# Layer 2's attention: the router's scatters sent four at a time, behind the value products of their slot

## The chip, the cores and the metric

The program runs on one core of a Trainium2 chip. Its time is the device time of one execution in microseconds (us); several runs are made and their median is compared. The core's engines work side by side, each on its own queue in order: TensorE (PE in the rows; PEld is its weight load), VectorE (DVE), ScalarE (ACT), GpSimd (POOL) and SyncE (SP), which only sends DMAs. They wait for each other by semaphores.

## What is computed

The reference is a stack of four layers on x of 128 sequences by 64 tokens by 128 channels, each with an attention to a context and a feed-forward part. The change lies where layer 2's attention runs, whose loop also does the routing for layer 2's mixture of experts:

```python
x = x + jnp.tanh(g_xattn[2]) * _L2_xattn_ref(_layernorm(x), ctx, ctx, mask, w_q, ..., b_o)   # 16 heads of 8
x = x + jnp.tanh(g_ffn[2]) * _L2_ffn_ref(_layernorm(x), gamma, beta, router_w, W1, W2)
...
# in _L2_ffn_ref: 8 experts, the best 2 of each token
logits = jnp.einsum('btd,ed->bte', xn, router_w)
probs = jax.nn.softmax(logits / TEMP, axis=-1)
w, idx = jax.lax.top_k(probs, K)
```

## The kernel before

The 8192 tokens are 64 tiles of 128, in 16 groups of G = 4. `cross_attention` handles one tile in a slot n; i = n // 4 is the group and s = n % 4 the slot in it. Every engine has its own `slot(n, i, s)`, and `over_tiles` writes them out one after another, for 64 tiles and 28 slots more (LAG = 7 groups), in which the router's later steps for the last groups run. No scheduler reorders anything: what stands in the code is the order in the engine's queue.

In each slot TensorE makes the scores of tile n + 1, then turns (transposes) the probabilities of tile n. Around that it has one larger piece: `make_k` and the value products of the group before, tiles 2 and 3, in slot 0; `make_q` in slot 1; `make_v` and the value products of tiles 0 and 1 in slot 2; the output projection in slot 3. The value products, `values(pair)` (L2509), are 64 small matrix products, and the last of them raises `pv_done` by one: it stands at 2i after slot 0 of group i and at 2i + 1 after slot 2. VectorE subtracts the row maximum in every slot (`shift`, L2649 and L2652), for which the next scores wait, and normalizes the value products in slots 1 and 3 (L2659, L2662).

Two small results come from GpSimd and are needed by VectorE soon after. `l_rstd` (L204, L206; slot 1) is used for the layer norm of group i + 2 in slot 2 (L212). `l_roots` (L2111; slot 3, one operation over 12 columns) is used for the router's norm in slot 0 of the next group (`l_gain`, L2230, then L2233 and L2238).

The routing of layer 2 is the class `PickTwo`. For a chunk of 8 tiles VectorE chooses two experts per token and computes the row each token goes to (steps `choose_first` in odd groups, `choose_second` and `place_chosen` in even ones, `weigh_chosen` in odd ones). GpSimd then sends, from group 7 on, two scatters for each tile: indirect DMAs (L2120) that write 128 rows of 512 bytes to DRAM, 128 of them in all. GpSimd also sends one gather per slot (L1973) for the results of layer 1's experts, for the group four ahead, so up to group 11. The names in the rows: `l_r_z` is the router's normalized x, `scratch_l_in` the DRAM array scattered into, `l_rows` the gathered rows.

Of the kernel before, what the change touches and what calls it, by code (L numbers as in the profile page):

```python
# [34 lines left out]
G = 4  # L35
GROUPS = TILES // G
# [3 lines left out]
DMA = 16  # L40
# [15 lines left out]
def reuse(eng, sem, value):  # L56

    if not (isinstance(value, int) and value <= 0):
        eng.wait_ge(sem, value)  # L59
# [121 lines left out]
class LayerNorm:  # L181
# [20 lines left out]
    def pool_rstd(self, pool, i):  # L202
        wait_apart(pool, self.var_done, i * G + G, self.chip.passed["pool"])
        pool.tensor_scalar(self.var_eps[:, :], self.mv[:, :, 1], LN_EPS, None, ALU.add).then_inc(self.eps_added, 1)  # L204
        pool.wait_ge(self.eps_added, i + 1)
        pool.tensor_tensor(self.rstd[:, :], self.var_eps[:, :], self.chip.neg_half[:, :], ALU.pow)\  # L206
            .then_inc(self.rstd_done, 1)
# [33 lines left out]
def constants(chip):  # L241

    nc, dram = chip.nc, chip.dram
    with Phase(chip, "const") as ph:
        loaded, gates, filled = ph.sem("loaded"), ph.sem("gates"), ph.sem("filled")
        g_raw = ph.sb("g_raw", [P, 8])
        with nc.Block() as block:
            @block.sync
            def _(sp):
                sp.dma_start(chip.ident[:, :], dram["ident"]).then_inc(loaded, DMA)  # L250
                sp.dma_start(g_raw[:, 0:4], dram["g_xattn"]).then_inc(loaded, DMA)
                sp.dma_start(g_raw[:, 4:8], dram["g_ffn"]).then_inc(loaded, DMA)
                sp.wait_ge(loaded, 3 * DMA)

            @block.gpsimd
            def _(pool):
                pool.memset(chip.neg_half[:, :], -0.5).then_inc(filled, 1)

            @block.scalar
            def _(act):  # L260
                act.wait_ge(loaded, 3 * DMA)
                act.activation(chip.tanh_g[:, :], g_raw[:, :], ACT.Tanh).then_inc(gates, 1)
# [1740 lines left out]
class NoRoute:  # L2003
# [10 lines left out]
    def pool_setup(self, pool):  # L2014
        pass

    def pool(self, pool, i, s):
        pass

    def tensor(self, pe, i, s, before):  # L2020
# [21 lines left out]
class PickTwo:  # L2042
# [58 lines left out]
        pool.memset(self.power[:, 2, :], 0.5).then_inc(self.filled, 1)  # L2101
        pool.wait_ge(self.filled, 5)

    def pool(self, pool, i, s):
        picks = self.picks
        if s == 3 and 0 <= i - 2 < GROUPS:
            g = i - 2
            pool.wait_ge(self.spread_done, g * 2 + 2)
            reuse(pool, self.z_done, (g - 1) * G)
            reuse(pool, self.gain_done, g - 1)  # L2110
            pool.tensor_tensor(self.roots[:, g % 2], self.spread[:, :, :], self.power[:, :, :], ALU.pow)\  # L2111
                .then_inc(self.roots_done, 1)

        c, part = divmod(i - 7, 2)
        if 0 <= c < self.CHUNKS:
            if part == 0 and s == 0:
                pool.wait_ge(self.routed, c + 1)
            n = c * self.T + part * G + s
            for k in range(picks.K):
                pool.indirect_dma_start(out=picks.rows_in,  # L2120
                                        out_offset=bass.IndirectOffsetOnAxis(ap=picks.slot_in[:, k, n:n + 1], axis=0),
                                        in_=picks.z[:, n, :], in_offset=None).then_inc(picks.scattered, DMA)

    def turned_out(self, pe, i):
        if 0 <= i - 3 < GROUPS:
# [181 lines left out]
def cross_attention(chip, name, gate, mask_of, after, joins, route_of, ahead=None):  # L2307
# [11 lines left out]
    with Phase(chip, name) as ph:  # L2319
# [11 lines left out]
        out = ph.sb("out", [P, 2, G, D])  # L2331
# [8 lines left out]
        p_turned, p_t_done, pv_done = ph.sem("p_turned"), ph.sem("p_t"), ph.sem("pv")  # L2340
# [6 lines left out]
        route = route_of(ph, chip, tail)  # L2347
# [4 lines left out]
        def over_tiles(slot):  # L2352

            for n in range(TILES + route.LAG * G):
                slot(n, n // G, n % G)

        def group(i, do, *more):
            if 0 <= i < GROUPS:
                do(i, *more)
# [5 lines left out]
        with nc.Block() as block:  # L2365
            @block.sync
            def _(sp):
                names = ((wq, "wq"), (wk, "wk"), (wv, "wv"), (wo, "wo"), (bk, "bk"), (bv, "bv"), (bo, "bo"), (bq, "bq"))
                for dst, what in names:
                    sp.dma_start(dst[:, :], dram[f"{name}_{what}"]).then_inc(w_in, DMA)  # L2370
                sp.dma_start(of_head[:, :], dram["of_head"]).then_inc(w_in, DMA)
                mask.load(sp)
                tail.load(sp)
                for i in range(GROUPS):
                    reuse(sp, v_made, i - 1)
                    sp.dma_start(ctx_t[:, i % 2], ctx_t_dram[:, i, :]).then_inc(ctx_in[i % 2], DMA)
                    if i == 1:
                        route.load(sp)
                    if ahead and i == 1:
                        ahead.start(sp)  # L2380

            @block.gpsimd
            def _(pool):
                parts = G * joined.picks.K if joins is not AsItIs else 0

                def gather(i, which):
                    joined.pool_gather(pool, i, range(which * parts // G, (which + 1) * parts // G))

                def slot(n, i, s):
                    group(i + 4, gather, s)  # L2390
                    if s == 0:
                        group(i - 2, lambda g: tail.pool_rstd(pool, g))
                    if s == 1:
                        group(i + 2, lambda g: ln.pool_rstd(pool, g))
                        group(i - 1, lambda g: tail.pool_residual(pool, g, z[:, g % R], proj_out))
                    if s == 2:
                        group(i - 2, lambda g: tail.pool(pool, g))
                    route.pool(pool, i, s)
                for i in range(4):
                    for which in range(G):  # L2400
                        gather(i, which)
                    if i == 0:
                        pool.memset(v_blocks[:, :, :, :, :], 0.0).then_inc(blocks_set, 1)
                        pool.wait_ge(blocks_set, 1)
                        for j2 in range(2):
                            pool.memset(v_blocks[half_rows(j2), :, :, :, 2 * HD + j2], 1.0).then_inc(blocks_set, 1)
                        pool.wait_ge(blocks_set, 3)
                        route.pool_setup(pool)
                    if i < 2:
                        ln.pool_rstd(pool, i)  # L2410
                pool.wait_ge(bias_done, 1)
                over_tiles(slot)

            @block.tensor
# [1184 lines left out]
```

## Time and profile before

| | us |
|---|---|
| median of 3 timed runs | 2786.68 |
| lowest and highest of them | 2780.58, 2786.93 |
| span of the profiled execution | 2897.0 |
| share of the span: TensorE, VectorE, ScalarE, GpSimd busy | 79%, 63%, 41%, 41% |
| mean granted TensorE clock | 0.854 |

The profiled execution is one execution, recorded by the hardware profiler; its own time is its span of 2897.0 us and the little that lies around it, so it took 4% more than the timed ones. Times within it are counted from the span's start. A row of the trace gives the start and the duration of an instruction, or of several alike in a row (x64), and in brackets how long the engine was idle before and what ended that. "issue" means that nothing which the profile shows was waited for.

### The profile page before, as it was taken

What the parts mean: (1) busy time and instruction counts of PE and PEld (TensorE: products, weight loads), DVE (VectorE), ACT (ScalarE), POOL (GpSimd) and SP (SyncE); (2) the same over time, 40 slices, a digit from 0 to 9 for tenths busy, and PEclk for the clock granted to TensorE, in tenths of its full rate; (3) what the DMA queues carried; (4) which work ended last, traced back from release to release, by engine and by line L of the source; (5) the groups of instructions that cost most, each with busy time, mean ns of one, the idle gap of its engine ahead of it and who ended that gap; (6) DMA issues with size and microseconds to landing.
All of it is one profiled execution on the core that took longest, in us unless ns stands there. A gap on an engine that the chain in (4) does not pass through costs nothing. (4 is left out here: it accounts for less than half of the span.)

```text
span 2897.0 us, 59646 instructions
## 1 busy us (share of the span) xinstructions
PE 2275.3 (79%) x20218; PEld 1760.5 (61%) x20218; DVE 1835.0 (63%) x5797; ACT 1197.1 (41%) x2400; POOL 1173.9 (41%) x1364
## 2 busy tenths in 40 slices
PE   4888799687729999995887786089974888879776
PEld 1455522286628888883655554089972665558665
DVE  7688667688746666664885676210014677864588
ACT  1566334244313333333654453034423555655332
POOL 4455268523451111114334444523335555435611
PEclk6788899788759999996997787589995899989898
DMA  7200011332010000003101100122221111100001
GB/s 207 93 19 20 29 44 45 103 108 61 22 55 24 24 24 24 24 16 109 29 25 34 30 27 23 43 64 71 71 80 39 32 35 35 27 2 10 7 26 33
DMA packets 153438, 129.78 MB, mean 45 GB/s; under 512 B 18996, under 2 KB 131390, under 8 KB 152392
## 3 DMA queue, kind: packets, MB, share of 16 engines
q1 hardware_dynamic: 130120, 92.31, 10.7%
q0 software_dynamic: 12288, 25.45, 3.0%
q10 hardware_dynamic: 10752, 8.39, 0.9%
q8 instruction: 164, 2.69, 0.4%
q14 instruction: 114, 0.93, 0.1%
HBM read 79.99 MB, written 46.10 MB: 44 GB/s over the span
## 5 line engine op out<-in xcount | busy, mean ns | idle before, releaser
L1826 PE MATMUL scores<-l1ffn_x_t,l1ffn_w 128*128 128x256 f32 x888 | 230.5, 383 | 0.0
L1791 POOL COPY l1ffn_w<-l_w_ahead 128x1032 f32 x74 | 75.2, 1047 | 347.3 <-DVE l1ffn_hid L1899 339.6
L1914 DVE SCALAR_TENSOR_TENSOR l1ffn_acc<-bank,l1ffn_xs,l1ffn_acc 128x128 f32<-128x128 f32 x518 | 157.9, 347 | 71.5 <-PE bank L1838 66.2
L2649 DVE TENSOR_REDUCE l_top<-scores 128x16 f32<-128x1024 f32 x128 | 155.5, 1215 | 61.3 <-DMA l1mix_ctx<-in_ctx 35.7
L2580 ACT ACTIVATE l_probs_t<-bank 128x512 f32<-128x512 f32 x256 | 140.6, 596 | 124.8 <-PE bank L237 109.0
L1838 PEld LDWEIGHTS bank<-l_w_ahead,l1ffn_hid 128*128 128x128 f32 x1184 | 178.3, 191 | 15.4 <-issue 0.3
L1838 PE MATMUL bank<-l_w_ahead,l1ffn_hid 128*128 x1184 | 179.6, 274 | 0.1
L3038 DVE COPY l2ffn_y<-bank 128x512 f32<-128x512 f32 x34 | 23.5, 692 | 241.8 <-PE bank L2943 241.8
L2509 PE MATMUL bank<-l_v_blocks,l_probs_t 128*64 128x18 f32 x4096 | 155.9, 220 | 21.8 <-issue 20.2
L237 PEld LDWEIGHTS bank<-ident,l_probs 128*128 128x128 f32 x1024 | 135.2, 158 | 59.1 <-issue 44.2
L2509 PEld LDWEIGHTS bank<-l_v_blocks,l_probs_t 128*64 128x64 f32 x4096 | 144.6, 150 | 37.9 <-issue 35.1
L2652 DVE TENSOR_TENSOR l_probs<-scores,l_top 128x1024 f32<-128x1024 f32 x128 | 156.8, 1225 | 13.4 <-DVE l_top L2649 0.5
L237 PE MATMUL bank<-ident,l_probs 128*128 128x128 f32 x1024 | 157.8, 302 | 8.5 <-issue 4.1
L1826 PEld LDWEIGHTS scores<-l1ffn_x_t,l1ffn_w 128*128 128x128 f32 x888 | 153.5, 193 | 13.1 <-issue 0.2
L1940 POOL DMA_INDIRECT l_gathered<-scratch_l_out,l_slot x128 | 126.1, 986 | 85.4 <-DVE x_all L1953 39.6
L2910 POOL COPY l2ffn_w_now<-l_w_ahead 128x512 f32 x136 | 83.6, 615 | 187.0 <-PE scores L2933 179.6
L1878 ACT ACTIVATE l1ffn_act<-scores,l1ffn_w 128x256 f32<-128x256 f32 x222 | 104.0, 468 | 125.2 <-PE scores L1826 125.2
L2933 PE MATMUL scores<-l2ffn_x_t,l2ffn_w_now 128*128 128x128 f32 x1088 | 145.0, 277 | 0.9 <-ACT l2ffn_x_t L2965 0.9
L2120 POOL DMA_INDIRECT scratch_l_in<-l_r_z,l_r_slot_in x128 | 130.2, 1017 | 37.1 <-issue 37.1
L2943 PE MATMUL bank<-l_w_ahead,l2ffn_hid_t 128*128 x1088 | 143.6, 275 | 0.0
L2933 PEld LDWEIGHTS scores<-l2ffn_x_t,l2ffn_w_now 128*128 128x128 f32 x1088 | 133.7, 194 | 1.3 <-ACT l2ffn_x_t L2965 1.3
L2943 PEld LDWEIGHTS bank<-l_w_ahead,l2ffn_hid_t 128*128 128x128 f32 x1088 | 132.3, 192 | 0.1
(497 smaller groups left out, 5848.3 us busy)
## 6 DMA issues: line engine op xcount, KB each, us to landing
l2ffn_xs<-scratch_l_in SPq DMA_DIRECT2D x136, 64.0 KB, 1.8
scratch_l_out<-l2ffn_y SPq DMA_DIRECT2D x34, 256.0 KB, 2.3
x_all<-scratch_x SPq DMA_DIRECT2D x32, 256.0 KB, 4.2
l_ctx_t<-in_ctx_t SPq DMA_DIRECT2D x32, 256.0 KB
l_w_ahead<-in_l_w SPq DMA_DIRECT2D x3, 2048.0 KB, 15.1
l1ffn_xs<-scratch_l_in SPq DMA_DIRECT2D x37, 136.0 KB, 2.2
scratch_l_out<-l1ffn_acc SPq DMA_DIRECT2D x37, 128.0 KB, 1.8
x_all<-in_x SPq DMA_DIRECT2D x16, 256.0 KB, 5.7
```

The costliest lines, as they stand in the source:

```text
L237: done = pe.transpose(bank[:, t * P:(t + 1) * P], src, ident[:, :])
L1826: mm = pe.matmul(bank[1 + m % HB][:, part * TP:(part + 1) * TP], w13[:, j % WR, k, c:c + P], x_t[:, j % 2], start=True, stop=True)
L1838: mm = pe.matmul(bank[5 + m // 2 % 2][:, c:c + D], hid[:, m % HK, t * P:(t + 1) * P], w2[:, bass.ds(groups[j][k], 1), n, :].rearrange("p a ...
L1914: v.scalar_tensor_tensor(out=acc[:, j % 2, t, :], in0=bank[5 + p % 2][:, c:c + D], scalar=xs[:, j % RING, t, D + e:D + e + 1], in1=acc[:, ...
L1940: pool.indirect_dma_start(out=self.rows[:, i % 2, t, k, :], out_offset=None, in_=self.picks.rows_out, in_offset=bass.IndirectOffsetOnAxis( ...
L2120: pool.indirect_dma_start(out=picks.rows_in, out_offset=bass.IndirectOffsetOnAxis(ap=picks.slot_in[:, k, n:n + 1], axis=0), in_=picks.z[:, ...
L2509: mm = pe.matmul(bank[6][half_rows(b), c:c + W], probs_t[:, n % RT, a, half_rows(b)], v_blocks[:, i % 2, t * 2 + b, hp, :], start=True, st ...
L2580: act.activation(probs_t[:, n % RT, half * 4:half * 4 + 4].rearrange("p a q -> p (a q)"), bank[4 + half][:, :], ACT.Identity).then_inc(p_t ...
L2649: v.tensor_reduce(peak, raw, AX.X, ALU.max).then_inc(topped, 1)
L2652: v.tensor_tensor(probs[:, n % R], raw, peak.unsqueeze(2).to_broadcast([P, HEADS, S]), ALU.subtract)\
L2933: mm = pe.matmul(bank[1 + j % HB][:, c * P:(c + 1) * P], w_now[:, j % WR, c * P:(c + 1) * P], x_t[:, j // 4 % 2, t * P:(t + 1) * P], start ...
L2943: mm = pe.matmul(bank[5 + q % 2][:, t * D:(t + 1) * D], hid_t[:, j % 2, c * P:(c + 1) * P], w2[:, bass.ds(chosen[j], 1), c, :].rearrange(" ...
```

## The change

`PickTwo.pool` gets the semaphore `pv_done`. From group 7 on, it sends the scatters of two tiles together in slots 0 and 2, four in a row, and none in slots 1 and 3. Ahead of each four stands a wait until the value products of the same slot are done. Numbers of scatters, addresses and data stay as they were.

```diff
-    def pool(self, pool, i, s):
+    def pool(self, pool, i, s, pv_done):
         picks = self.picks
...
             if part == 0 and s == 0:
                 pool.wait_ge(self.routed, c + 1)
-            n = c * self.T + part * G + s
-            for k in range(picks.K):
-                pool.indirect_dma_start(out=picks.rows_in,
-                                        out_offset=bass.IndirectOffsetOnAxis(ap=picks.slot_in[:, k, n:n + 1], axis=0),
-                                        in_=picks.z[:, n, :], in_offset=None).then_inc(picks.scattered, DMA)
+            if s in (0, 2):
+                pool.wait_ge(pv_done, min(2 * i + s // 2, 2 * GROUPS))
+                first = c * self.T + part * G + s
+                for n in (first, first + 1):
+                    for k in range(picks.K):
+                        pool.indirect_dma_start(out=picks.rows_in,
+                                                out_offset=bass.IndirectOffsetOnAxis(ap=picks.slot_in[:, k, n:n + 1], axis=0),
+                                                in_=picks.z[:, n, :], in_offset=None).then_inc(picks.scattered, DMA)
...
-                    route.pool(pool, i, s)
+                    route.pool(pool, i, s, pv_done)
```

GpSimd's queue in group 7, the first with scatters, and the start of group 8, before. L1973 is the gather that begins a slot, L2120 are the scatters:

```order
L1973 DMA l_rows<-scratch_l_out,l_slot 128x128
L2120 DMA scratch_l_in<-l_r_z,l_r_slot_in 67584x128 x2
L1973 DMA l_rows<-scratch_l_out,l_slot 128x128
L204 TENSOR_SCALAR l_ln_var_eps<-l_ln_mv 128x4
L206 TENSOR_TENSOR l_ln_rstd<-l_ln_var_eps,neg_half 128x4
L2120 DMA scratch_l_in<-l_r_z,l_r_slot_in 67584x128 x2
L1973 DMA l_rows<-scratch_l_out,l_slot 128x128
L2120 DMA scratch_l_in<-l_r_z,l_r_slot_in 67584x128 x2
L1973 DMA l_rows<-scratch_l_out,l_slot 128x128
L2111 TENSOR_TENSOR l_roots<-l_spread,l_power 128x12
L2120 DMA scratch_l_in<-l_r_z,l_r_slot_in 67584x128 x2
```

The same place after the change; the scatters are now L2123, and each four stands behind its wait:

```order
L1973 DMA l_rows<-scratch_l_out,l_slot 128x128
L2123 DMA scratch_l_in<-l_r_z,l_r_slot_in 67584x128 x4
L1973 DMA l_rows<-scratch_l_out,l_slot 128x128
L204 TENSOR_SCALAR l_ln_var_eps<-l_ln_mv 128x4
L206 TENSOR_TENSOR l_ln_rstd<-l_ln_var_eps,neg_half 128x4
L1973 DMA l_rows<-scratch_l_out,l_slot 128x128
L2123 DMA scratch_l_in<-l_r_z,l_r_slot_in 67584x128 x4
L1973 DMA l_rows<-scratch_l_out,l_slot 128x128
L2111 TENSOR_TENSOR l_roots<-l_spread,l_power 128x12
```

The scatters behind `l_rstd` and behind `l_roots` have moved: four stand ahead of each of the two operations instead, with one gather between.

GpSimd's queue at the end of the phase, before (-) and after (+), where no gathers are left:

```order
 L2111 TENSOR_TENSOR l_roots<-l_spread,l_power 128x12
-L2120 DMA scratch_l_in<-l_r_z,l_r_slot_in 67584x128 x42
-L2365 UNCONDITIONAL_BRANCH
+L2123 DMA scratch_l_in<-l_r_z,l_r_slot_in 67584x128 x40
+L2368 UNCONDITIONAL_BRANCH
 L153 ISA
```

Two scatters that stood behind the last `l_roots` stand ahead of it now.

## Rows read from the trace of the kernel before

**Rows 1.** The page's first line.

```profile
span 2897.0 us, 59646 instructions
```

**Rows 2.** Windows between starts of `l_roots`: length, busy (count) by engine, clock, DMA.

```profile
core 0: us, PE busy (x) PEld busy (x) DVE busy (x) ACT busy (x) POOL busy (x), PEclk, DMA share, GB/s
...
1447.08:1468.34 21.26, 18.68 (x312) 13.86 (x311) 20.09 (x54) 14.26 (x23) 7.64 (x7) 1.00 0.10 27
1468.34:1497.22 28.88, 22.94 (x308) 16.91 (x308) 20.41 (x54) 13.92 (x24) 7.65 (x7) 0.81 0.08 20
1497.22:1526.92 29.70, 24.22 (x314) 17.93 (x313) 22.53 (x63) 14.85 (x23) 14.03 (x14) 0.84 0.11 33
1526.92:1564.04 37.12, 28.46 (x318) 20.73 (x317) 20.68 (x55) 15.23 (x25) 15.65 (x16) 0.73 0.10 30
1564.04:1596.92 32.88, 26.88 (x314) 19.88 (x313) 22.55 (x63) 15.18 (x23) 15.94 (x16) 0.76 0.11 33
1596.92:1633.23 36.31, 27.95 (x319) 20.61 (x318) 20.86 (x55) 15.11 (x26) 16.20 (x16) 0.74 0.10 30
1633.23:1664.68 31.45, 24.30 (x313) 17.71 (x312) 22.51 (x63) 14.75 (x23) 15.91 (x15) 0.82 0.12 35
1664.68:1694.76 30.08, 25.11 (x318) 19.02 (x317) 20.84 (x55) 15.21 (x25) 12.36 (x11) 0.78 0.09 28
1694.76:1719.83 25.07, 21.81 (x321) 16.57 (x320) 21.86 (x62) 15.36 (x25) 11.98 (x11) 0.94 0.07 22
```

**Rows 3.** Timeline of group 8: a burst of six (first, last) and the value products.

```profile
1529.41 1.03 POOL L2120 DMA_INDIRECT scratch_l_in<-l_r_z,l_r_slot_in  x1 [0.20 <-issue]
...
1532.43 1.11 PE L2509 MATMUL bank<-l_v_blocks,l_probs_t 128*64 128x18 f32 x31
...
1535.16 0.33 PE L2509 MATMUL bank<-l_v_blocks,l_probs_t 128*64 128x18 f32 x4 [1.13 <-issue]
...
1535.93 0.97 POOL L1973 DMA_INDIRECT l_rows<-scratch_l_out,l_slot  x1 [0.30 <-issue]
...
1538.06 1.35 PE L2509 MATMUL bank<-l_v_blocks,l_probs_t 128*64 128x18 f32 x21 [0.53 <-issue]
```

**Rows 4.** Timeline of group 5, ahead of the scatters.

```profile
1452.59 2.05 PE L2509 MATMUL bank<-l_v_blocks,l_probs_t 128*64 128x18 f32 x64
...
1457.38 1.04 POOL L206 TENSOR_TENSOR l_ln_rstd<-l_ln_var_eps,neg_half 128x4 f32<-128x4 f32 x1
...
1459.88 1.15 DVE L212 TENSOR_SCALAR l_z<-x_all,l_ln_mv,l_ln_rstd 128x128 f32<-128x128 f32 x4
...
1463.04 2.05 PE L2509 MATMUL bank<-l_v_blocks,l_probs_t 128*64 128x18 f32 x64
...
1471.35 0.22 DVE L2230 SCALAR_TENSOR_TENSOR l_gain<-l_roots,tanh_g 128x4 f32<-128x4 f32 x1
```

**Rows 5.** Timeline of group 12: the last of a burst of four, and the value products.

```profile
1671.05 2.05 PE L2509 MATMUL bank<-l_v_blocks,l_probs_t 128*64 128x18 f32 x64
...
1671.92 0.95 POOL L2120 DMA_INDIRECT scratch_l_in<-l_r_z,l_r_slot_in  x1 [0.30 <-issue]
```

**Rows 6.** DMA queues from 1500 to 1570 us: packets, MB, share of 16 engines.

```profile
q8 instruction: 5, 0.08, 0.4%
```

**Rows 7.** Timeline of group 12, slots 2 and 3, and what follows.

```profile
1680.48 0.81 PE L2729 MATMUL scores<-l_drop,l_twice 128*128 128x256 bf16 x4 [2.69 <-DVE l_probs L2652]
...
1688.10 3.61 PE L2509 MATMUL bank<-l_v_blocks,l_probs_t 128*64 128x18 f32 x64
...
1699.48 0.22 DVE L2230 SCALAR_TENSOR_TENSOR l_gain<-l_roots,tanh_g 128x4 f32<-128x4 f32 x1
```

**Rows 8.** Timeline of the phase's end: first and last of the 42 scatters.

```profile
1790.69 0.36 DVE L2659 RECIPROCAL l_rsum<-bank 128x32 f32<-128x32 f32 x1 [9.09 <-remote]
...
1796.00 2.30 POOL L2111 TENSOR_TENSOR l_roots<-l_spread,l_power 128x12 f32<-128x12 f32 x1 [6.98 <-DVE l_spread L2224]
...
1812.30 1.03 POOL L2120 DMA_INDIRECT scratch_l_in<-l_r_z,l_r_slot_in  x1 [0.19 <-issue]
...
1864.85 0.95 POOL L2120 DMA_INDIRECT scratch_l_in<-l_r_z,l_r_slot_in  x1 [0.30 <-issue]
```

More of the change, by code:

```diff
@@ L2102, in pool_setup, with pool @@
         pool.wait_ge(self.filled, 5)
-    def pool(self, pool, i, s):
+    def pool(self, pool, i, s, pv_done):
         picks = self.picks
```

## The prediction, made before the result was known

> **What bounds the kernel now.** I began with the page: 2897.0 us of span [rows 1]. The three timed runs have a median of 2786.68 us, so this recorded execution is 110.3 us (4%) longer than they are. I make every sum as a difference within the recorded span, and add it to the median; what a difference in the trace is worth in a timed run is a question of its own, below.
>
> The change lies in the attention of layer 2, so I cut that stretch at the starts of `l_roots`, which GpSimd computes once in a group [rows 2]. The reader is to see three things there. Before any scatter is sent a group takes 21.26 us, with VectorE busy for 20.09 of them and TensorE at full clock: VectorE bounds it. In the next one, still without scatters, the router's work begins, and it takes 28.88 us at a granted clock of 0.81. Then the groups with scatters and gathers follow: 29.70, 37.12, 32.88, 36.31 and 31.45 us. Here VectorE is busy for only 20.7 to 22.6 us, TensorE counts as busy but at a clock of 0.73 to 0.84, so it is slow TensorE work that VectorE waits for. The two after them have scatters and no gathers: 30.08 and 25.07. Router work alternates between two kinds of group, so I have two calm values: about 29.5 us (mean of 28.88 and 30.08) for even groups, 25.1 for odd ones.
>
> Next, what happens in a slow group. After `l_roots` GpSimd sends scatter, scatter, gather, scatter, scatter, gather without a pause, from 1529.41 to 1535.93: 6.52 us for five steps, 1.30 us each. TensorE's value products begin at 1532.43, run 31 of 64, then come in handfuls with pauses that nothing in the profile explains, and the last 21 start at 1538.06 [rows 3]. In all they take 7.0 us (to 1539.41), where a calm set takes 2.05 [rows 4]. Beside a burst of four scatters and no gather the same products take 2.05 us again [rows 5]. So a burst of six disturbs TensorE's instruction stream, and one of four hardly does.
>
> **The change part by part.** It computes nothing less. The 128 scatters stay, with the same addresses. Four things move.
>
> (a) *Bursts.* A half-group's burst was six long; it becomes four scatters and a gather, then `l_rstd` or `l_roots`, then one gather. It begins when the value products are over, so these are spared. Upper bound of the relief: the five groups over their calm values, 4.6 + 7.6 + 7.8 + 6.8 + 6.4 = 33.2 us [rows 2]. Lower bound: none. The pauses have no semaphore behind them, and the recorded execution is 110.3 us longer than the timed ones, over three times this whole excess. A stall with no cause in the program is the likeliest thing to belong to the recording rather than to the kernel. I take a quarter, -8.3 us.
>
> On the pauses themselves two rules of the Trainium skill bear. Its page "Runtime: NRT & Kernel Launch", section "Instruction fetch mechanics", says that TensorE's instructions are refilled ahead in blocks of 256 from a store of 2048; the trace agrees on the block (five packets with 0.08 MB, 16 KB each [rows 6]), and by that rule a burst of DMAs cannot starve TensorE of instructions in 4 us, and the relief would be 0. Its page "NOTIFIC — the notification-queue block", section 7.1, says that the path for trace records holds an engine back rather than lose records inside; no run here shows that, and by it too the timed relief would be 0.
>
> (b) *l_roots comes late.* This is the new wait. In the calm half-group the value products end at 1463.04 + 2.05 = 1465.09, and VectorE uses `l_roots` at 1471.35 [rows 4]. After the change the products release four scatters, behind which stand the gather of slot 3 and then `l_roots`: five issues at 1.30 are 6.5 us, and 2.30 for the operation, so it is ready at 1473.9 and with 0.2 of gaps at 1474.1: 2.7 us late. VectorE is full there, and all that follows in its queue is late: `l_gain`, the router's z, and the shift of the next tile, for which TensorE's scores wait. In an even group the products end at 1688.10 + 3.61 = 1691.71 and `l_roots` is used at 1699.48 [rows 7]; ready would be 1691.7 + 9.0 = 1700.7, 1.2 late.
>
> (c) *l_rstd comes late.* Products end at 1452.59 + 2.05 = 1454.64, VectorE normalizes at 1459.88 [rows 4]. New: 1454.64 + 6.5 + 1.3 (1.04 for the second of its two operations [rows 4], some 0.3 for the small first) + 0.1 = 1462.5, 2.7 late. This does not add in full: a VectorE that `l_roots` made late comes later to this point as well, while the burst is started by TensorE's products. Odd groups also have three small router instructions ahead of it (`weigh_chosen`), even ones seven or eight (`choose_second`). I count 0.5 in odd groups, 0 in even ones.
>
> So 3 odd groups at 3.2 and 2 even ones at 1.2 are 12.0 us. Without gathers, one issue fewer: 1.4 us in each of two odd groups, 0 in the even ones: 2.8. Together +14.8 us. If issues took only 1.0 us in a timed run, all of these shrink by 1.5 us or to nothing, and some 5 us would be left; that is the low bound, and nothing excludes it. Adding (b) and (c) fully in odd groups gives the upper one, 2.2 more in three, +21.
>
> (d) *Clock.* A VectorE that is 2.7 us late opens a pause of that size in TensorE's work between slots. The even group shows what one does: after an idle of 2.69 us the next value products take 3.61 us instead of 2.05 and the clock of the group is 0.78 [rows 2, 7]. If each of four odd groups went that way, it would cost 29.5 - 25.1 = 4.4 us each, 17.6 in all; if none, 0. The pause falls in another slot than that one, where the products of the next half are farther off, so I take one group's worth, +4.4.
>
> (e) *The end.* The phase ends when GpSimd has sent its last scatter. From 1812.30 to 1864.85 are 42 scatters, 1.28 us apart [rows 8]. After the change 40 are left there instead of 42: -2.6. But the eight ahead of the last `l_roots` but one were sent before 1790, where GpSimd then waited for VectorE until 1796.00; now they wait for the last value products (seen by VectorE at 1790.69): 8 x 1.28 = 10.2 us instead of 5.3, +4.9. Together +2.3.
>
> Sum: -8.3 + 14.8 + 4.4 + 2.3 = **+13.2 us, 2799.9 us**, which I call 2800.
>
> The wait instructions themselves, 32 at most, cost nothing: GpSimd has nothing else to do while it waits except the scatters themselves, and the gathers behind it are for the group four ahead.
>
> **Rivals.** *Relief in full.* If the pauses are there in the timed runs too, -33.2 + 14.8 + 2.3 = -16.1 us: 2770.6, and with the late steps at their low bound 2760.8. For it: the groups with a four-burst are the quick ones. It decides from a relief above 17 us on, half of the excess. Against it: the 110.3 us. Chance 0.33.
>
> *They cancel.* Half of the relief, or short issues that leave (b) and (c) at 5 us: 2787, within 0.3% (8.4 us, about what a measurement here can tell from no change). Chance 0.23.
>
> *The burst only moves.* Five issues after the value products lie beside slot 1's and 2's score and v products; if TensorE pauses there instead, VectorE's shift is late, which nothing covers. No relief and a clock as in even groups: 14.8 + 17.6 + 2.3 = +34.7, 2821. Against it: the burst of four does no harm [rows 5], and TensorE waits for VectorE there anyway. Chance 0.06.
>
> **How the numbers follow.** My own forecast, late `l_roots` and `l_rstd` outweighing the relief, has 0.38; its own range is 2790 to 2815. Low end of the range: between the relief rival's two values, 2763. High end: short of the burst-moves rival, 2817; some 0.15 is left out on both sides. Faster: 0.33. Within 0.3%: the cancelling case, and a piece of my forecast's low side, 0.26. Slower: the rest, 0.41.
>
> **What would show it.** Right on (b): VectorE's `l_gain` waits for GpSimd's `l_roots` by 1 to 3 us in most groups, where it now waits twice. (c): z's normalization waits for `l_rstd` by under 1 us. (a): value products of 2.05 or 3.6 us, never 7, and groups of some 27 to 31 us where they were 30 to 37; the recorded span may well get shorter while the timed runs get longer, which would be the sign that the pauses are the recording's. (d): odd groups at a clock under 0.9. (e): 40 scatters after the last `l_roots`. Wrong I would be if timed runs gain as much as the trace, or if `l_roots` is never waited for because VectorE comes later still.

## The result, and the profile after

The changed kernel takes **2792.16 us** (median of 8 runs, 2784.79 to 2801.41), the kernel before, timed beside it, 2780.77 us (8 runs, 2779.98 to 2786.93): a ratio of **1.0033**, 95% interval 1.0020 to 1.0046. It is slower by some 9 us by the ratio, 11.4 by the two medians. In the recorded executions it looks the other way round: the span went from 2897.0 us [rows 1] to 2799.6.

The page of the kernel after: span, busy shares, and the group of the scatters (busy, mean ns | idle before, what ended it).

```profile
span 2799.6 us, 59654 instructions
...
PE 2230.2 (80%) x20218; PEld 1739.4 (62%) x20218; DVE 1832.7 (65%) x5797; ACT 1195.6 (43%) x2400; POOL 1170.2 (42%) x1364
...
L2123 POOL DMA_INDIRECT scratch_l_in<-l_r_z,l_r_slot_in x128 | 125.3, 979 | 137.9 <-PE bank L2512 103.5
```

GpSimd now idles 103.5 us for the value products ahead of its scatters. That is the wait; whether it costs anything is read from who waits behind it. GpSimd in group 7 after:

```profile
1495.43 0.99 POOL L2123 DMA_INDIRECT scratch_l_in<-l_r_z,l_r_slot_in  x1 [6.63 <-PE bank L2512]
...
1499.41 0.97 POOL L2123 DMA_INDIRECT scratch_l_in<-l_r_z,l_r_slot_in  x1 [0.30 <-issue]
1500.69 1.01 POOL L1973 DMA_INDIRECT l_rows<-scratch_l_out,l_slot  x1 [0.30 <-issue]
...
1502.06 1.04 POOL L206 TENSOR_TENSOR l_ln_rstd<-l_ln_var_eps,neg_half 128x4 f32<-128x4 f32 x1
...
1507.53 1.00 POOL L2123 DMA_INDIRECT scratch_l_in<-l_r_z,l_r_slot_in  x1 [3.13 <-PE bank L2512]
...
1512.66 0.99 POOL L1973 DMA_INDIRECT l_rows<-scratch_l_out,l_slot  x1 [0.31 <-issue]
1513.67 2.31 POOL L2111 TENSOR_TENSOR l_roots<-l_spread,l_power 128x12 f32<-128x12 f32 x1
```

And VectorE in groups 7 to 9, the places where it waits for these two results:

```profile
1503.21 1.21 DVE L212 TENSOR_SCALAR l_z<-x_all,l_ln_mv,l_ln_rstd 128x128 f32<-128x128 f32 x4 [2.39 <-POOL l_ln_rstd L206]
...
1515.23 0.69 DVE L2811 TENSOR_TENSOR l_out<-bank,l_bias 128x512 f32<-128x512 f32 x1 [1.43 <-PE bank L2457]
1516.08 0.27 DVE L2233 SCALAR_TENSOR_TENSOR l_gain<-l_roots,tanh_g 128x4 f32<-128x4 f32 x1 [0.16 <-POOL l_roots L2111]
...
1528.52 1.21 DVE L212 TENSOR_SCALAR l_z<-x_all,l_ln_mv,l_ln_rstd 128x128 f32<-128x128 f32 x4 [0.19 <-POOL l_ln_rstd L206]
...
1547.73 0.27 DVE L2233 SCALAR_TENSOR_TENSOR l_gain<-l_roots,tanh_g 128x4 f32<-128x4 f32 x1 [1.16 <-POOL l_roots L2111]
...
1559.88 1.21 DVE L212 TENSOR_SCALAR l_z<-x_all,l_ln_mv,l_ln_rstd 128x128 f32<-128x128 f32 x4 [1.31 <-POOL l_ln_rstd L206]
```

The reader is to see the chain: value products, four scatters and a gather at some 1.3 us each, then the small operation, then a VectorE that stands idle for it. The burst is 6.3 us from its start to the end of the gather (1495.43 to 1501.70); `l_rstd` is there 1.4 us later, and VectorE has been idle for 2.39 us by then.

The value products are in one piece again. This set of group 8 answers to the 31 + 4 + ... + 21 pieces of [rows 3]:

```profile
1518.55 2.05 PE L2512 MATMUL bank<-l_v_blocks,l_probs_t 128*64 128x18 f32 x64
```

The groups of the kernel after follow as windows, with the columns of [rows 2]. I cut them at the starts of `l_spread` here and below, the VectorE result that `l_roots` is made from: `l_roots` itself is moved by the wait, and a cut at it would count its lateness in one group and give it back in the next. First groups 7 to 11, then 13, then four stretches that the whole document uses: groups 7 to 11 (with gathers), 12 to 15, 16 and 17 (where the slots have little work left), and the end, up to the clearing of the next phase's buffers.

```profile
1484.98:1511.11 26.13, 22.42 (x312) 16.99 (x312) 22.35 (x62) 14.76 (x23) 13.68 (x13) 0.83 0.12 35
1511.11:1541.56 30.45, 25.27 (x320) 19.78 (x319) 20.88 (x55) 14.99 (x25) 14.56 (x14) 0.78 0.12 34
1541.56:1567.78 26.22, 21.46 (x316) 15.73 (x316) 22.39 (x63) 14.79 (x24) 16.83 (x17) 0.89 0.15 44
1567.78:1597.93 30.15, 24.21 (x316) 18.18 (x315) 20.72 (x55) 15.17 (x25) 14.96 (x14) 0.78 0.11 34
1597.93:1624.15 26.22, 20.75 (x312) 15.49 (x312) 22.39 (x62) 14.92 (x23) 16.84 (x17) 0.89 0.15 44
...
1653.91:1679.39 25.48, 19.48 (x310) 14.38 (x308) 21.74 (x61) 14.74 (x23) 13.00 (x13) 0.90 0.08 27
...
1484.98:1624.15 139.17, 114.11 (x1568) 86.17 (x1568) 108.73 (x294) 74.62 (x119) 76.87 (x74) 0.83 0.13 38
1624.15:1728.31 104.16, 85.59 (x1190) 66.10 (x1189) 80.12 (x205) 54.72 (x88) 43.05 (x40) 0.83 0.08 24
1728.31:1756.55 28.24, 16.61 (x154) 14.58 (x152) 16.69 (x68) 5.22 (x12) 20.07 (x18) 0.50 0.12 38
1756.55:1822.02 65.47, 4.32 (x28) 3.54 (x28) 12.22 (x52) 1.68 (x5) 43.45 (x45) 0.50 0.13 43
```

Beside [rows 2] the slow groups are quick: 26 to 30 us for 30 to 37. So a comparison of these two traces says that the change gained, and the timed runs say that it lost. The first question of the experiments is which trace of before to believe.

### The profile page after: what moved, and what is told of

Read it like the earlier page. It is cut to its first block and busy times, and to the rows that moved or that the text cites. A ratio compares the mean times of both kernels' runs of the same rounds, so it can differ in the third digit from the quotient of the medians.

```text
span 2799.6 us, 59654 instructions
## 1 busy us (share of the span) xinstructions
PE 2230.2 (80%) x20218; PEld 1739.4 (62%) x20218; DVE 1832.7 (65%) x5797; ACT 1195.6 (43%) x2400; POOL 1170.2 (42%) x1364
## 5 line engine op out<-in xcount | busy, mean ns | idle before, releaser
L2123 POOL DMA_INDIRECT scratch_l_in<-l_r_z,l_r_slot_in x128 | 125.3, 979 | 137.9 <-PE bank L2512 103.5
L2512 PEld LDWEIGHTS bank<-l_v_blocks,l_probs_t 128*64 128x64 f32 x4096 | 132.7, 145 | 12.9 <-issue 11.1
L2512 PE MATMUL bank<-l_v_blocks,l_probs_t 128*64 128x18 f32 x4096 | 139.2, 217 | 1.7 <-ACT l_r_z_t L2174 0.9
```

The costliest lines, as they stand in the source:

```text
L2123: pool.indirect_dma_start(out=picks.rows_in, out_offset=bass.IndirectOffsetOnAxis(ap=picks.slot_in[:, k, n:n + 1], axis=0), in_=picks.z[:, ...
L2512: mm = pe.matmul(bank[6][half_rows(b), c:c + W], probs_t[:, n % RT, a, half_rows(b)], v_blocks[:, i % 2, t * 2 + b, hp, :], start=True, st ...
```

## The experiments

Theory A: the pauses in TensorE's value products belong to the one recorded execution of before, and what the timed runs show is the price of a late `l_rstd` and `l_roots`. Rival B: the pauses are in the timed runs as well, the relief is real, and something dearer covers it. Rival C: it is the grouping by four, or sending behind the value products, that costs, not the two late results.

Some kernels move the code by a line or more, so that L2509 of before is L2512 after, and L2120 is L2121 to L2124. A ratio is against the kernel before, timed on the same chip between the runs; 0.0010 is 2.8 us.

**The kernel before once more** (no edit).

> The kernel before, unchanged, profiled a second time. Theory A (the stalls of TensorE in groups 7 to 11 of the first trace belong to that one recorded execution): the span is near the timed runs, 2780 to 2800 us, the windows of groups 7 to 11 are about 28, 29, 25, 29 and 25 us, not 30 to 37, and the value products take 2.05 or 3.6 us. Theory B (the kernel has these stalls in every execution): the span is again some 2890 us with groups of 30 to 37 us. Timed ratio to the kernel before 1.000 under both.

2783.92 us, ratio 1.0005 (0.9996 to 1.0014), and a recorded span of 2783.1 us, 113.9 less than the first; this execution took 2784.9 us in all, within 1 us of the median. Its first line, groups 7 to 11 and 13, and the stretches:

```profile
span 2783.1 us, 59646 instructions
```

```profile
1481.89:1506.85 24.96, 22.69 (x325) 18.11 (x325) 22.43 (x62) 15.77 (x25) 14.03 (x13) 0.87 0.14 39
1506.85:1535.52 28.67, 22.27 (x308) 16.48 (x307) 20.57 (x54) 14.00 (x24) 15.63 (x15) 0.83 0.13 38
1535.52:1559.25 23.73, 19.80 (x322) 15.22 (x322) 22.33 (x63) 15.40 (x25) 15.92 (x15) 0.99 0.16 46
1559.25:1587.97 28.72, 22.69 (x310) 16.43 (x309) 20.57 (x55) 14.38 (x24) 15.62 (x15) 0.81 0.13 38
1587.97:1612.92 24.95, 22.56 (x325) 17.75 (x325) 22.42 (x63) 15.66 (x25) 15.92 (x15) 0.88 0.15 44
...
1641.71:1664.77 23.06, 18.99 (x317) 14.40 (x316) 21.66 (x62) 14.70 (x24) 11.97 (x11) 1.00 0.08 24
...
1481.89:1612.92 131.03, 110.01 (x1581) 83.98 (x1581) 108.33 (x295) 75.21 (x121) 77.11 (x73) 0.87 0.14 41
1612.92:1714.19 101.27, 82.81 (x1184) 63.65 (x1183) 79.72 (x206) 54.35 (x89) 44.25 (x40) 0.86 0.08 25
1714.19:1737.63 23.44, 13.30 (x148) 11.29 (x146) 16.75 (x69) 4.48 (x11) 19.05 (x16) 0.65 0.11 38
1737.63:1805.77 68.14, 4.32 (x28) 3.54 (x28) 12.19 (x52) 1.68 (x5) 45.37 (x46) 0.50 0.13 43
```

The same code, the same bursts of six, and groups 7 to 11 take 131.03 us where [rows 2] has 167.46. They alternate between 28.7 and 24 to 25, close to the calm values (29.5 and 25.1) that the prediction had taken from the groups beside them. The value products of group 8 that [rows 3] shows in pieces are whole, though a burst of six stands beside them as it did there (below: its first issue, the products, its last issue):

```profile
1509.68 1.03 POOL L2120 DMA_INDIRECT scratch_l_in<-l_r_z,l_r_slot_in  x1 [0.20 <-issue]
...
1512.69 2.05 PE L2509 MATMUL bank<-l_v_blocks,l_probs_t 128*64 128x18 f32 x64
...
1516.19 0.98 POOL L1973 DMA_INDIRECT l_rows<-scratch_l_out,l_slot  x1 [0.30 <-issue]
```

Nor did the first recording lose its time beside the scatters alone: 15.0 of the 113.9 us were gone when group 7 began (at 1496.89 us there, at 1481.89 here), before the first of them.

This is the trace to compare with. The four stretches add up to 323.88 us here and to 337.04 after, +13.2.

**Four at a time, without the wait.**

```diff
             if s in (0, 2):
-                pool.wait_ge(pv_done, min(2 * i + s // 2, 2 * GROUPS))
                 first = c * self.T + part * G + s
```

> The scatters four at a time in slots 0 and 2 as in the changed kernel, but without the wait for the value products. Theory A (what costs is that l_roots and l_rstd stand behind a burst which starts only at the end of the products): GpSimd sends each four as soon as its queue comes to it, some 5 us before the products end, both operations are ready in time, and the +9 us of the changed kernel are gone: ratio 0.998 to 1.001. Theory B (the grouping by four is what costs): ratio about 1.003, as with the wait.

2778.78 us, ratio 0.9992 (0.9983 to 1.0000). The whole loss is gone. Groups 7 to 11 take 130.97 us, as before, and the last stretch 65.45, as after. So grouping costs nothing and even gains the two scatters that leave the end; the wait is what costs. That ends the first half of rival C.

**The wait alone**: the scatters of before, two in each slot, with the change's wait in slots 0 and 2.

```diff
+            if s in (0, 2):
+                pool.wait_ge(pv_done, min(2 * i + s // 2, 2 * GROUPS))
             n = c * self.T + part * G + s
```

> The kernel before with the scatters two in each slot, plus the same waits for the value products ahead of those of slots 0 and 2. Only two scatters and a gather then stand between the end of the products and l_rstd or l_roots: 3 x 1.3 = 3.9 us instead of 6.5. Theory A (late operations): l_roots is ready 5.2 + 1.1 = 6.3 us after the products, about when VectorE wants it, so little is lost: ratio 1.000 to 1.002. But the other two scatters follow the operation and the burst behind it is unchanged. Theory B (any wait that keeps GpSimd idle costs because its queue is nearly full): ratio 1.003 or more.

2786.32 us, ratio 1.0013 (1.0004 to 1.0021); the stretches give +3.2 us, 2.7 of them in groups 7 to 11 (133.74). Three issues stand between the wait and the small operation instead of five, each result is 2.6 us less late (VectorE waits for `l_roots` by 0.25 to 0.27 us in groups 8, 10 and 12, for `l_rstd` never), and the loss is about a third. GpSimd idled 90.0 us at this wait, nearly the 103.5 of the change, so the idle time is not the price. It goes by what stands between the value products and the small operation, as theory A wants it.

**Four at a time without a wait, but behind `l_rstd` and `l_roots`** (slots 1 and 3).

```diff
-            if part == 0 and s == 0:
+            if part == 0 and s == 1:
                 pool.wait_ge(self.routed, c + 1)
-            if s in (0, 2):
-                pool.wait_ge(pv_done, min(2 * i + s // 2, 2 * GROUPS))
-                first = c * self.T + part * G + s
+            if s in (1, 3):
+                first = c * self.T + part * G + s - 1
```

> Four scatters at a time, without a wait, in slots 1 and 3, so behind l_rstd and behind l_roots instead of ahead of them. Nothing stands between the value products and the two operations but a gather. Theory A (late operations): ratio 0.997 to 1.001, no wait of VectorE for l_roots beyond those of the kernel before. Theory B (grouping costs): ratio 1.003 again.

2783.99 us, ratio 1.0010 (1.0000 to 1.0019). Groups 7 to 11 take 130.94. The end takes 70.85 us, 2.7 more than before and 5.4 more than after: 44 scatters are left behind the last `l_roots` instead of 42 and 40. The last stretch is thus worth 1.35 us for each scatter left (5.38 / 4).

**Both waits kept, in that same place.** Only the place of the scatters differs from the change. The edit is shown against the version just above:

```diff
             if s in (1, 3):
+                pool.wait_ge(pv_done, min(2 * i + s // 2, 2 * GROUPS))
                 first = c * self.T + part * G + s - 1
```

> Both waits kept, but the four scatters stand in slots 1 and 3, behind l_rstd and l_roots instead of ahead of them. Only the place differs from the change. Theory A, what costs is that l_rstd and l_roots stand behind a late burst: then the wait itself is free here (the value products of slots 0 and 2 are long over), and the ratio is 1.001, as of the same order without waits (1.0010). Rival, sending behind the value products costs in itself (the scatters then lie beside score and v products of TensorE, or the wait takes time): 1.003 or more, as the change.

2785.56 us, ratio 1.0009 (1.0000 to 1.0018), as without the waits. The stretches, groups 7 to 11 and the end:

```profile
1478.26:1609.31 131.05, 109.86 (x1581) 83.53 (x1581) 108.28 (x294) 75.05 (x121) 74.25 (x71) 0.87 0.14 40
...
1732.42:1803.26 70.84, 4.31 (x28) 3.53 (x28) 12.20 (x52) 1.68 (x5) 47.28 (x48) 0.50 0.13 44
```

131.05 for 131.03: bursts of four sent behind the value products, with the wait, are free as long as the two results stand ahead of them. GpSimd idled only 1.8 us at this wait, since it came there when the products were nearly always done; so the run tells what the place of the burst is worth, not what a long wait is. What remains of rival C falls.

**The wait in slot 0 alone**, so that only `l_rstd` can be late by it, **and in slot 2 alone**, for `l_roots`.

```diff
             if s in (0, 2):
-                pool.wait_ge(pv_done, min(2 * i + s // 2, 2 * GROUPS))
+                if s == 0:
+                    pool.wait_ge(pv_done, min(2 * i + s // 2, 2 * GROUPS))
```

> The change with its wait ahead of the scatters of slot 0 alone; the four of slot 2 go out as soon as GpSimd comes to them. So only l_rstd (slot 1) can be late by the wait, l_roots not. Theory A, each wait makes the operation behind its burst late: VectorE's L212 waits for l_rstd by 1 to 2.5 us in three or four groups, its l_gain for l_roots no more than in the kernel before (3 times), the groups that the change lengthened by 3 us are lengthened by about half of that, and the ratio to the kernel before is 1.001 to 1.002 (about +4 us, half of the change's 9). Rival, only l_roots matters since everything behind it is late: ratio 0.9992 as without any wait. Rival, one of the two is enough and they overlap: 1.003.

> The change with its wait ahead of the scatters of slot 2 alone. Only l_roots (slot 3) can be late by the wait. Theory A: l_gain waits for l_roots by about 1 us or more in most groups, L212 waits for l_rstd in none, ratio 1.001 to 1.002 (about +4 us), and its difference from the version without a wait (0.9992) and that of the slot 0 one add up to the change's 0.0041, that is some 11 us. Rival, they overlap, since a VectorE late by l_roots comes late to L212 too: each by itself gives most of it, 1.0025 to 1.003. Rival, only l_rstd matters: 0.9992.

Slot 0: 2791.94 us, ratio 1.0041 (1.0028 to 1.0054). Slot 2 (`if s == 2`): 2789.54 us, ratio 1.0032 (1.0021 to 1.0043). Theory A's numbers (1.001 to 1.002 each) missed: by the timed runs each wait alone costs as much as both, nearer to the rival of an overlap in both expectations. The first two stretches, slot 0 and then slot 2:

```profile
1480.94:1618.61 137.67, 112.06 (x1571) 84.88 (x1571) 108.90 (x295) 74.38 (x119) 78.64 (x75) 0.85 0.13 39
1618.61:1722.04 103.43, 85.22 (x1193) 66.14 (x1192) 80.05 (x206) 55.40 (x90) 43.09 (x40) 0.85 0.08 25
```

```profile
1479.74:1613.30 133.56, 108.86 (x1578) 81.21 (x1578) 108.42 (x294) 75.69 (x121) 77.80 (x73) 0.89 0.13 39
1613.30:1718.50 105.20, 85.91 (x1181) 64.62 (x1180) 79.93 (x206) 54.50 (x87) 47.06 (x41) 0.82 0.08 25
```

What VectorE waited for came as theory A had it: with slot 0 alone 2.39, 2.38 and 2.38 us for `l_rstd` in groups 7, 9 and 11; with slot 2 alone 2.87, 1.15, 2.87 and 1.16 us for `l_roots` in groups 8 to 11. But the second kind hardly cost anything: with slot 2 alone, groups 7, 8, 10 and 11 take 24.96, 28.59, 29.00 and 24.83 us, as before within 0.3, and all of the +2.5 lies in group 9 (26.18 for 23.73). Group 8 shows why, with slot 2 alone and then before:

```profile
1510.86 0.27 DVE L2234 SCALAR_TENSOR_TENSOR l_gain<-l_roots,tanh_g 128x4 f32<-128x4 f32 x1 [2.87 <-POOL l_roots L2111]
...
1530.64 0.36 DVE L2663 RECIPROCAL l_rsum<-bank 128x32 f32<-128x32 f32 x1 [4.22 <-PE bank L2513]
```

```profile
1532.88 0.36 DVE L2659 RECIPROCAL l_rsum<-bank 128x32 f32<-128x32 f32 x1 [6.73 <-PE bank L2509]
```

In an even group VectorE waits for the value products 20 us later anyway, and that wait gets shorter by about as much as `l_roots` was late: its idle time in group 8 is 7.09 us in both. An odd group has no such reserve. There VectorE waited for the value products by 1.13 us before (groups 7 and 11) or for nothing (group 9), so a late result lengthens it by what goes beyond that.

Stretch by stretch, against the second trace of before:

| us over before | groups 7-11 | 12-15 | 16-17 | end | sum | timed, by the ratio |
|---|---|---|---|---|---|---|
| no wait | -0.1 | -1.9 | -0.1 | -2.7 | -4.7 | -2.2 |
| slot 0 alone | +6.6 | +2.2 | +1.2 | -2.7 | +7.4 | +11.4 |
| slot 2 alone | +2.5 | +3.9 | +2.5 | -2.7 | +6.2 | +8.9 |
| both (the change) | +8.1 | +2.9 | +4.8 | -2.7 | +13.2 | +9.2 |
| both, recorded again | +8.3 | +2.8 | +2.3 | -2.5 | +10.9 | +12.8 |

In groups 7 to 11 the two waits nearly add (6.6 + 2.5 = 9.1 for 8.1 and 8.3), in the four groups behind them they don't (2.2 + 3.9 for 2.9). Why is not shown; the version without a wait already differs from before by 1.9 us there. Over the version without a wait the traces give 12.0 and 10.9 us for one, 17.8 and 15.6 for both: a good half each, and an overlap of 5 to 7. The timed intervals are 3 to 5 us wide to either side, so they can't tell this share.

**The change once more.**

> The changed kernel itself once more, with a recorded execution of its own. The first gave a ratio of 1.0033, each wait alone gave 1.0041 and 1.0032, the version without a wait 0.9992. If the two waits overlap, the ratio is 1.003 to 1.004 again, and the recorded groups 7 to 11 take 4 to 8 us in all over those of the second trace of the kernel before (131.0 us), no more than with one wait (137.7 and 136.8). If they add, and the first measurement was a low one, it is 1.006 to 1.008 and the groups stay at 141.

2794.34 us, ratio 1.0046 (1.0029 to 1.0063). It fell between the two cases named: the groups repeat to 0.2 us (last line of the table; cut at `l_roots` as in the expectation they are 141.4 for 141.0), so they add more than I had expected, and the ratio is only a little above that of one wait. What varies from one recorded execution to the next is groups 16 and 17, +4.8 and +2.3.

**No scatter at all in groups 7 to 15**, the sharpest test of the relief: only the gathers stay there, no scatter is sent ahead of group 16, and the 72 scatters of the first 36 tiles go out at the very end.

```diff
-        if 0 <= c < self.CHUNKS:
+        if i >= GROUPS and 0 <= c < self.CHUNKS:
...
-            n = c * self.T + part * G + s
-            for k in range(picks.K):
+            last = i == GROUPS + 6 and s == G - 1
+            for n in [c * self.T + part * G + s] + list(range((GROUPS - 7) * G) if last else []):
+                for k in range(picks.K):
...
```

> The kernel before with no scatter ahead of group 16: the 72 scatters of the first 36 tiles are sent at the very end, behind the last of the others. The same 128 scatters with the same rows, so nothing is left out. Groups 7 to 15 of the attention then run with gathers alone or with no DMA from GpSimd. If bursts of scatters disturb TensorE in a calm execution too (the rival, on which my relief term rested), groups 7 to 15 become shorter than in the second trace of the kernel before (24.95 odd, 28.7 even) by 1 us or more each. If the bursts cost nothing there (theory A), the windows are the same within 0.3 us, and the time grows by the 72 scatters at 1.28 us, about 92 us, less what of the 46 us burst was ahead of the last l_roots: 2870 in all, ratio 1.03.

2868.36 us, ratio 1.0306 (1.0291 to 1.0321), +85 us. Groups 7 to 11 and 12 to 15:

```profile
1479.57:1610.63 131.06, 109.89 (x1581) 83.65 (x1581) 108.18 (x295) 75.01 (x121) 38.08 (x35) 0.87 0.09 22
1610.63:1711.57 100.94, 84.31 (x1184) 65.33 (x1183) 79.78 (x206) 54.62 (x89) 11.66 (x8) 0.85 0.02 4
```

131.06 with GpSimd half as busy, 131.03 with all the bursts: the scatters cost these groups nothing. And the four stretches grow by 85.3 us in the trace, as the timed runs do, so nothing was gained in these that the trace doesn't show. Rival B falls.

**A version that beats both**: no wait, and from chunk 4 on all scatters of a chunk in its first group.

```diff
-            if s in (0, 2):
-                pool.wait_ge(pv_done, min(2 * i + s // 2, 2 * GROUPS))
+            if c >= 4:
+                first = c * self.T + 2 * s
+                for n in (first, first + 1) if part == 0 else ():
...
+            elif s in (0, 2):
```

> Four at a time without a wait, and from chunk 4 on (group 15) all 16 pairs of a chunk are sent in its first group instead of half in each of two. Meant as a better version: the end of the phase is bound by GpSimd's row of scatters at 1.28 us, and those sent earlier leave it. If eight more scatters fit into GpSimd's idle time ahead of the last l_roots without delaying it, the end is up to 10 us sooner and the ratio 0.996 to 0.998. If they only delay l_roots in groups 15 to 17 by as much as they save at the end, the ratio is 0.999 to 1.0, as without this.

2777.89 us, ratio 0.9981 (0.9972 to 0.9989). It is faster than before by some 5 us, and by 3 than without this step by the ratios, whose intervals overlap; the stretches give 6.6 and 1.9. Against before, groups 12 to 15 take 2.2 us less, 16 and 17 take 3.3 less and the end 1.4 less. That is short of the 10 us hoped for at the end: 36 scatters are left behind the last `l_roots` instead of 40, but `l_roots` itself comes later, and VectorE waits 9.82 us for it there instead of 4.79.

## Why the prediction came out as it did

Forecast +13.2 us, to 2800; measured +9.2 by the first ratio and +12.8 by the second, 2792.16. The direction was right, and so was what costs: `l_roots` and `l_rstd` come late behind the burst. The relief set against it was wrong, and so was the price of being late. The point was 7.8 us too high; 5.9 of this is the base: the median of the three runs shown was 2786.68, that of eight 2780.77. The sum itself is right to a few us (the traces have +13.2 and +10.9), but by luck: -8.3 us stand for a relief that is not there, and +19.2 for what cost 11.0.

- **(a) the relief, -8.3: the step that failed.** It took a quarter of 33.2 us that were not there to be relieved, on the reading that a burst of six disturbs TensorE. The bursts cost 0.0 us in groups 7 to 11 (131.06 without, 131.03 with them). The reason given against the relief, that pauses without a semaphore in an execution 110 us too long are likely the recording's, was the right one and deserved the whole weight; the rival with the full relief had 0.33, the one with half of it a part of 0.23, for a quantity that measured 0. That the recorded span would get shorter and the timed runs longer was named as its sign, and came. The Trainium skill's page "Runtime: NRT & Kernel Launch", section "Instruction fetch mechanics", by whose rule the relief would be 0, agrees with these two windows; whether trace records held TensorE back in the first recording, as the Trainium skill's page "NOTIFIC — the notification-queue block", section 7.1, would allow, no run here shows.
- **(b) and (c), +14.8: the right waits, over-priced, and wrongly shared.** Groups 7 to 15 grew by 11.0 us (8.1 + 2.9), whatever the clock did included. The lateness is as worked out: in group 7 `l_roots` starts 6.4 us behind the products' end and takes 2.3, and with the wait in slot 2 alone VectorE waits 2.87 and 1.15 us for it, foreseen at 2.7 and 1.2. What failed is "VectorE is full there": those 2.87 us cost the even groups nothing, since the wait for the value products behind them takes them up. `l_rstd` was taken for 0.5 in odd groups, with a wait under 1 us as its sign, and VectorE waits 2.39 and 1.31 us for it; by itself it makes +6.6 in groups 7 to 11, `l_roots` +2.5. In the change, where `l_rstd` has made VectorE late already, `l_roots` is waited for by 0.16 to 1.20 us. Nor does a wait of 2.39 cost 2.39: in slot 3 the kernel before waited 1.13 us for the value products anyway (below), and group 7 is 1.17 longer, about the difference. Even groups were to cost 1.2 and cost 1.8 and 1.4; this was not traced further.

```profile
1504.21 0.36 DVE L2659 RECIPROCAL l_rsum<-bank 128x32 f32<-128x32 f32 x1 [1.13 <-PE bank L2509]
```

- **(d) the clock, +4.4: not shown.** Its sign came (odd groups at 0.83 to 0.90), and groups 9 and 13, the only ones at full clock before (0.99 and 1.00), grew by 2.5 and 2.4 us, against 1.2 and 1.3 in groups 7 and 11. But a wait explains the difference: before, VectorE waited 1.13 us in groups 7 and 11 and not at all in 9 and 13; in the change it waits 2.3 to 2.5 us in all four. And with the wait in slot 0 alone groups 11 and 13 kept a clock of 0.96 and 0.97, and still took 26.18 and 25.50 us, as in the change at 0.89 and 0.90 (26.22 and 25.48). What the lower clock cost in even groups (0.83 and 0.81 before, 0.78 after) no run separates.
- **(e) the end, +2.3: one part right.** Forty scatters for 42: -2.7 (foreseen -2.6). The +4.9 for the eight scatters behind the last value products rested on 6.98 us in which GpSimd waited for VectorE in the first recording [rows 8]. In the second it goes from the eighth scatter into `l_roots` without a pause, 3.3 us behind `l_spread`; in the two recordings of the change that distance is 5.2 and 3.3, so the eight cost 1.9 us once and nothing once. The rest of the +4.8 and +2.3 in groups 16 and 17 is 2.9 and 2.3 us more in group 16, where VectorE waits 1.25 and 3.13 us for `l_roots` instead of 0.48.
- **The range** (2763 to 2817) held the time; its part below 2790 stood for relief or for short issues, and neither came.

## What to carry to other kernels

Before a stall in a trace is costed, the recorded span is held against the timed runs. Here it was 4% longer, the excess was not the kernel's, and a second recording was worth more than any argument from the first. A wait on a queue that carries both bulk and small urgent results is priced by what stands behind it in that queue, not by the idle time that it shows: 103.5 us of idle here, for 11 to 15 us by the timed runs and 16 to 18 by the traces over the version without it, and 90.0 us of idle with fewer issues between for a third of that. With the small results ahead of the wait there was nothing to pay. What a late result costs is read from where its reader waits next: 2.87 us for `l_roots` cost nothing where a longer wait followed in the same group, 2.4 us for `l_rstd` cost 1.2 where 1.13 us followed, and all of it where nothing did.

## What the runs showed of the hardware

One recorded execution of twelve was 110 us longer than the timed runs, with TensorE stopping for 0.5 to 1.1 us within a set of value products and no semaphore behind it [rows 3]; the other eleven have spans within 0.3% of the median of their own kernel. In groups 7 to 11 it cost 36.4 us (167.46 for 131.03), ahead of group 7 15.0. What made it stop was not found, since it did not come again: that it stood beside the bursts of scatters was no cause, as the same bursts in the second recording show.

An indirect DMA of 128 rows took GpSimd 1.27 to 1.3 us at nearly every issue (0.97 us and 0.30 of gap), in bursts of four or six, beside TensorE's value products or behind them.
